# Moving the scans of the first 32 tokens ahead of the last projection, and five banks for the products of the last 32

### Which function is being tuned?

```python
x = x + xattn(layernorm(x), ctx)          # 16 heads of 64, softmax over 1601 keys, @ Wo + bo
x = x + ssm(layernorm(x))                 # 64 tokens, 256 channels, 64 states
x = x + ffn(layernorm(x))                 # 256 x 256, both operands quantized to FP6 in blocks of 32

# the middle of ssm, token by token (xn: RMS norm; dt: softplus of a projection)
dA = exp(dt[..., None] * A)
h = dA * h + dt[..., None] * b[:, None, :] * xn[..., None]
y = einsum('mdn,mn->md', h, c)            # then (y + xn * D) @ out_proj.T
```

### Which lines change?

All eight scans of part 0, their `u` and their gates now stand ahead of the projection of part LAST; all of part 0's reductions stand behind it. For that, `u` 1 goes to bank 0 and `u` 2 to bank 3, with waits of their own. The `u` of part LAST go round five banks in place of three. The transposes of the FFN weight go to bank 1 and stand before the last attention projection, `rows` moves behind the last `u` and half of it behind `y_proj`, and `mean` (in bank 3) moves behind the variance of the FFN's norm. Part LAST's reductions run in order of number. The core of the diff:

```diff
-    fw_ps, c_ps, out_ps, var_ps, fT_ps = bank[3], bank[4], bank[5], bank[6], bank[1]
-    mean_ps = bank[0][0:NQ, 3 * P:3 * P + 1]
-    u_ps = [[misc if i == 0 else bank[3] if i % 2 else bank[6] for i in range(NCH[0])],
-            [(misc, bank[6], bank[3])[i % 3] for i in range(NCH[LAST])]]
+    fw_ps, c_ps, out_ps, var_ps, fT_ps = bank[1], bank[4], bank[5], bank[6], bank[1]
+    mean_ps = bank[3][0:NQ, 0:1]
+    U_BANKS = 5
+    u_ps = [[misc, bank[0]] + [bank[3] if i % 2 or i == 2 else bank[6] for i in range(2, NCH[0])],
+            [(misc, bank[6], bank[3], bank[4], bank[5])[i % U_BANKS] for i in range(NCH[LAST])]]
...
 # GpSimd: gates 6 and 7 of part 0 before part LAST's work
-            for i in range(6):
+            for i in range(NCH[0]):
                 tail(0, "gate", i)
...
-            tail(0, "gate", 6)
             tail(LAST, "seed", 1)
...
-            tail(0, "gate", 7)
...
 # ScalarE: the copy of the FFN weight
+            tail(LAST, "fw", 0)
             tail(LAST, "square", 0)
...
-            tail(LAST, "fw", 0)
             tail(LAST, "ffn_quant", 0)
...
 # VectorE
             tail(0, "scan", 1)
             low_of_group(TILES - 1, 0)
+            tail(0, "scan", 2)
             low_of_group(TILES - 1, 1)
...
-            tail(0, "scan", 2)
             tail(0, "scan", 3)
+            tail(0, "scan", 4)
             for k in range(3):
                 normalize_o(TILES - 1, k)
-            tail(0, "scan", 4)
             add_out(TILES - 2)
+            tail(0, "scan", 5)
+            tail(0, "scan", 6)
             add_out(TILES - 1)
-            tail(0, "scan", 5)
+            tail(0, "scan", 7)
             for name in ("project", "b_low", "rs", "dt_bias", "dt", "dtx"):
                 tail(LAST, name, 0)
...
-            tail(0, "scan", 6)
-            tail(LAST, "scan", 0)
-            tail(0, "scan", 7)
-            tail(LAST, "scan", 1)
-            tail(LAST, "scan", 2)
-            tail(LAST, "scan", 3)
-            tail(LAST, "scan", 4)
-            tail(LAST, "mean", 0)
-            for i in range(5, 8):
+            for i in range(NCH[LAST]):
                 tail(LAST, "scan", i)
...
             tail(LAST, "ffn_quant", 0)
+            tail(LAST, "mean", 0)
             tail(LAST, "ffn_out", 0)
...
 # TensorE: waits of u of part LAST
-                        pe.wait_ge(s_scan[0], NCH[0] - 2 if i == 0 else NCH[0] - 1 if i == 1 else NCH[0])
+                        pe.wait_ge(s_scan[0], NCH[0])
                         pe.wait_ge(s_xD[p], 1)
-                        wait(pe, s_scan[p], i - 2)
+                        wait(pe, s_scan[p], i + 1 - U_BANKS)
...
 # TensorE: order behind the last scores
+            tail(0, "u", 1)
             transpose_group(last, 0)
-            tail(0, "u", 1)
             pv_group(last - 1, 3)
+            tail(0, "u", 2)
             for g in range(1, NG):
                 transpose_group(last, g)
             pv_group(last, 0)
-            tail(0, "u", 2)
             tail(0, "u", 3)
             pv_group(last, 1)
-            pv_group(last, 2)
             transpose_o(last - 1)
             tail(0, "u", 4)
+            pv_group(last, 2)
+            project_v(last - 1)
             pv_group(last, 3)
-            project_v(last - 1)
-            tail(0, "reduce", 0)
+            project_out(last - 1)
+            tail(0, "u", 5)
             transpose_o(last)
-            project_out(last - 1)
+            tail(0, "u", 6)
+            tail(LAST, "fw", 0)
             project_v(last)
-            tail(0, "u", 5)
-            tail(0, "u", 6)
-            tail(0, "reduce", 1)
+            tail(0, "u", 7)
             project_out(last)
             tail(LAST, "project", 0)
-            tail(0, "u", 7)
-            tail(0, "reduce", 2)
-            tail(LAST, "rows", 0)
-            tail(0, "reduce", 3)
+            for i in range(4):
+                tail(0, "reduce", i)
             tail(LAST, "dtx_cols", 0)
             tail(0, "reduce", 4)
             tail(0, "reduce", 5)
-            for i in range(4):
+            for i in range(U_BANKS):
                 tail(LAST, "u", i)
-            tail(LAST, "mean", 0)
-            tail(LAST, "u", 4)
+            tail(0, "reduce", 6)
             tail(LAST, "u", 5)
-            tail(0, "reduce", 6)
             tail(LAST, "u", 6)
             tail(0, "reduce", 7)
             tail(LAST, "u", 7)
-            tail(LAST, "fw", 0)
-            for i in (0, 1, 4, 2, 5, 3, 6, 7):
+            tail(LAST, "rows", 0)
+            for i in (0, 1, 2, 3, 4, 5, 6, 7):
                 tail(LAST, "reduce", i)
             tail(LAST, "y_proj", 0)
             tail(LAST, "ffn_quant", 0)
+            tail(LAST, "mean", 0)
             tail(LAST, "ffn_transpose", 0)
```

More of the change, by code:

```diff
@@ L1088, in tail @@
                     dve.wait_ge(s_mean, 1)
-                    mark(dve.tensor_tensor(out_mean[:], mean_ps, xmv[:, 0:1], ALU.add))
+                    link(dve.tensor_tensor(out_mean[:], mean_ps, xmv[:, 0:1], ALU.add))
                 if name == "y":
@@ L1287, in transpose_group @@
                     wait(pe, s_ptL, NG * t + g - 1)
+                if t == TILES - 1 and g == 2:
+                    pe.wait_ge(s_scan[0], 2)
                 for k in range(n):
@@ L1393, in tail @@
                     pe.wait_ge(s_fwq, QUANT_OPS)
-                    pe.wait_ge(s_scan[LAST], 6)
+                    pe.wait_ge(s_ptL, NG * TILES)
                     for k in range(4):
@@ L1399, in tail @@
                 if name == "rows":
-                    pe.wait_ge(s_bL, NP)
+                    pe.wait_ge(s_scan[LAST], 4)
                     for h in range(2):
                         pe.matmul(c_ps[NQ * h:NQ * h + NQ, 0:HW], rc[:, h, :], ident[:], start=True, stop=False)
-                        pe.matmul(out_ps[0:NQ, HW * h:HW * h + HW], rc[:, h, :], ident[:], start=h == 0, stop=False)
                 if name == "mean":
-                    pe.wait_ge(s_dxL, NP)
+                    pe.wait_ge(s_y, NP)
                     for m in range(PAIRS):
@@ L1423, in tail @@
                         if i == 1:
+                            pe.wait_ge(s_exp, NG * (TILES - 1) + 1)
+                        if i == 2:
                             pe.wait_ge(s_exp, NG * TILES)
-                        if i == 2:
+                        if i == 3:
+                            pe.wait_ge(s_scan[0], 3)
+                        if i == 4:
                             pe.wait_ge(s_o, TILES - 1)
-                        wait(pe, s_scan[0], i - 1)
+                        if i >= 5:
+                            pe.wait_ge(s_scan[0], i - 1)
                     else:
-                        pe.wait_ge(s_scan[0], NCH[0] - 2 if i == 0 else NCH[0] - 1 if i == 1 else NCH[0])
+                        pe.wait_ge(s_scan[0], NCH[0])
                         pe.wait_ge(s_xD[p], 1)
-                        wait(pe, s_scan[p], i - 2)
+                        wait(pe, s_scan[p], i + 1 - U_BANKS)
                     u = pe.matmul(u_ps[p][i][:], dtx_cols[p][:, P * h:P * h + P], b_diag[p][g], start=True, stop=p < LAST)
@@ L1443, in tail @@
                     if p < LAST and i == 0:
-                        pe.wait_ge(s_ptL, NG * TILES)
+                        pe.wait_ge(s_wdT, 1)
                     if p == LAST and i == half[0]:
@@ L1464, in tail @@
                     last.then_inc(s_yp, 1)
+                    for h in range(2):
+                        pe.matmul(out_ps[0:NQ, HW * h:HW * h + HW], rc[:, h, :], ident[:], start=h == 0, stop=False)
                     for h in range(2):
```

### What did one profiled run look like?

The page is one execution under the profiler, slowest core; times in us unless marked ns, Lnnn a source line. Parts: engine busy times, 40 slices in busy tenths (PEclk is TensorE's granted clock), DMA queues, the critical chain, the costliest instruction groups (busy, mean ns, idle before and its releaser), DMA issues.

```text
span 166.5 us, 3492 instructions; the slowest of 8 cores (163.5 to 166.5 us)
## 1 busy us (share of the span) xinstructions
PE 144.1 (87%) x969; PEld 128.6 (77%) x969; DVE 94.6 (57%) x214; ACT 76.5 (46%) x217; POOL 61.8 (37%) x87
## 2 busy tenths in 40 slices
PE   5842999899999999999999997889989959999423
PEld 5732898799898999999999995878987748897210
DVE  1263654769448439467537277177545696492541
ACT  3133068866547644543453764771225769110010
POOL 4055034660400300000207399934419999500000
PEclk9965599999999999999999999999996985599975
DMA  3999999700000000000006200000003400000000
GB/s 85 210 291 307 316 289 237 151 0 0 4 0 0 6 0 4 4 0 0 4 0 168 86 4 0 2 2 0 4 0 90 168 2 0 0 0 0 4 4 16
DMA packets 6289, 10.23 MB, mean 61 GB/s; under 512 B 925, under 2 KB 3902, under 8 KB 6142
## 3 DMA queue, kind: packets, MB, share of 16 engines
q1 hardware_dynamic: 6270, 10.00, 21.7%
HBM read 9.92 MB, written 0.08 MB: 60 GB/s over the span
## 4 chain that ended last, share of the span: by engine, by line
PE 70%; issue 7%; DMA 5%; DVE 5%; ACT 4%; POOL 3%; SPq 3%; POOLq 0%; DVEq 0%; ACTq 0%
PE bank L1450 11%; PE bank L1309 9%; PE bank L1290 6%; DMA decay<-wq 5%; PE bank L1311 4%; PE bank L1432 4%; PE bank L1271 4%; PE bank L1280 3%; PE bank L1274 3%; PE bank L1281 3%; PE bank L1277 3%; PE bank L1360 3%; POOL decay L414 2%; PE bank L1343 2%; PE bank L1346 2%
## 5 line engine op out<-in xcount | busy, mean ns | idle before, releaser
L1309 PE MATMUL bank<-rows,ptH 128*128 128x386 f32 (+1 forms) x104 | 33.7, 376 | 1.0 <-DVE qpL L946 0.7
L722 ACT ACTIVATE ptH<-bank 128x384 fp32r<-128x384 f32 (+1 forms) x32 | 16.4, 518 | 21.8 <-PE bank L1290 21.8
L1311 PE MATMUL bank<-rows,ptL 128*128 128x194 f32 (+1 forms) x104 | 26.3, 253 | 0.0
L960 DVE TENSOR_REDUCE cmax<-bank 128x1 f32<-128x384 f32 (+2 forms) x32 | 18.1, 566 | 13.5 <-PE bank L1281 13.4
L971 DVE TENSOR_TENSOR ptL<-bank,ptH 128x384 fp32r<-128x384 f32 (+1 forms) x32 | 18.7, 587 | 11.7 <-ACT ptH L722 11.5
L1077 DVE TENSOR_TENSOR_SCAN state<-decay,bank 128x512 f32<-128x512 f32 x16 | 18.9, 1209 | 6.0 <-PE bank L1435 3.9
L1309 PEld LDWEIGHTS bank<-rows,ptH 128*128 128x128 f32 (+1 forms) x104 | 19.6, 189 | 1.5 <-issue 1.5
L1311 PEld LDWEIGHTS bank<-rows,ptL 128*128 128x128 f32 (+1 forms) x104 | 19.9, 191 | 0.1
L1450 PE MATMUL bank<-decay,ident 128*128 128x256 f32 x64 | 19.1, 440 | 0.0
L714 ACT ACTIVATE prob<-bank,nmax 128x384 f32<-128x384 f32 (+2 forms) x32 | 17.3, 593 | 0.7 <-DVE nmax L964 0.6
L1290 PE MATMUL bank<-ident,prob 128*128 128x128 f32 (+1 forms) x104 | 16.6, 276 | 0.0
(11 more groups left out here) (245 smaller groups left out, 276.6 us busy)
## 6 DMA issues: line engine op xcount, KB each, us to landing
decay<-wq SPq DMA_DIRECT2D x4, 256.0 KB, 8.5
decay<-wk SPq DMA_DIRECT2D x4, 256.0 KB, 8.9
wo_s<-wo SPq DMA_DIRECT2D x1, 1024.0 KB, 8.6
bcr<-bc_scratch SPq DMA_DIRECT2D x2, 512.0 KB, 4.4
ct<-bc_scratch SPq DMA_DIRECT2D x2, 512.0 KB, 4.5
state<-ctxT SPq DMA_DIRECT2D x4, 192.0 KB, 6.5
bcr<-ctx SPq DMA_DIRECT2D x2, 288.0 KB, 10.0
state<-ctxT SPq DMA_DIRECT2D x2, 256.0 KB, 5.6
```

The source lines that it names most:

```text
L722: act.activation(ptH[i % PT_BUFS][:, 0:n, :], pt_of(t, g)[:, 0:n * P].rearrange("p (n q) -> p n q", n=n), ACT.Copy).then_inc(s_ptH, 1)
L960: ins = dve.tensor_reduce(cmax[:, t % 2, c:c + 1], bank[c][:, 0:n], AX.X, ALU.max)
L1309: pe.matmul(o_of(t)[:, 0:RW], ptH[i % PT_BUFS][0:m, k, :], rows[0:m, k0 + k, :], start=k0 + k == 0, stop=False)
L1311: last = pe.matmul(o_of(t)[:, 0:RH], ptL[i % PT_BUFS][0:m, k, :], rows[0:m, k0 + k, 0:RH], start=False, stop=k0 + k == KT - 1)
```

### What were the times without the change?

| what | before |
|---|---|
| time, median of 3 runs | 167.36 us (167.36 to 167.53) |
| the profiled execution's own time | 168.09 us |
| its span on the slowest core (core 0) | 166.5 us |
| spans of the eight cores | 163.5 to 166.5 us |
| mean granted TensorE clock, core 0 (others) | 0.909 (0.918 to 0.928) |
| TensorE / VectorE / ScalarE / GpSimd busy | 87% / 57% / 46% / 37% of the span |
| chain that ended last: TensorE's share | 70% |

### Did it help?

Change in run time: -3.0%.

The changed kernel took 162.87 us, median of four runs (161.69 to 163.47), against 167.44 us (167.36 to 167.71): a ratio of 0.970, 95% interval 0.964 to 0.976. The profiled execution took 162.5 us, its span is 160.9 us on the slowest core (core 1), and the eight spans are 158.3 to 160.9 us. Some executions of any of these kernels fall into a slower state of the chip; ratios are taken over the others, and the profiles with three banks and with five banks alone were taken in that state.

A forecast was written before the change was run, and what follows sets the result against it. The prediction saw the kernel's end as a relay of VectorE scans and TensorE, with scans idle for shared banks. Its sum, 3.7 + 1.2 + 0.3 - 1.0 - 0.7 = 3.5 us saved, gave 163.9 us, range 161.3 to 167.0.

The forecast's parts named there:

- The product for scan i waits for scan i-2 to give its bank back: Scans of the second 32 tokens: waits of 1.37, 1.02 and 1.34 us for three shared banks; five banks save 3.7 us.
- One scan less among the last eight: Last eight scans: one scan of the first part no longer stands among them, saving 1.2 us.
- FFN transposes and an earlier start: In front of the last reductions: the FFN transposes (0.93 us) leave the path, overlapping the earlier start; counted as 0.3 us.
- The mean costs nothing in its new place: Final quantization: the late mean lies in TensorE's idle time there and adds no time.
- First scan later by 1.0 us: Behind the last projection: four first-part reductions instead of two delay the transposes feeding the first scan by about 1.0 us.
- ScalarE's decays hold the last scan by 0.7 us: End of the scans: ScalarE's late decays hold the last scan back by perhaps another 0.7 us.
- The rival, the lower clock on the last reductions: Lower clock on four or five of the last eight reductions, 1.0 us each: about 168.0 us; slower by over 0.2%: 0.16.

### Why was the prediction right, and where it was not?

The main cause of the 4.6 us is TensorE's clock during the last 32 tokens' scans. Before, TensorE idled 1.91 us in front of the third product `u` and then ran at a granted clock of 0.50, the lower of its two levels, for most of the eight scans. After, hardly any idle time is left there (0.04 us in 9.23 us on the slowest core) and the clock is 1.00 on all eight cores. Two runs show it: the kernel before with useless matmuls put into that idle time, and nothing else changed, took 165.0 us instead of 167.6 us; and the changed kernel with three banks took 168.3 us, but 163.25 us once its short waits for banks were filled with useless matmuls.

- *Time and direction.* 163.9 us (161.3 to 167.0) was forecast, 162.87 us measured. The direction and the place, the stretch of the last eight scans, were right. That the sum came within 1.1 us is partly luck: on the slowest cores the delay of the first scan cost 2.3 us more than forecast, and the shorter last reductions (2.1 us more than forecast), the shorter end of the attention (1.06 us) and a hold by ScalarE that did not come (0.7 us) made up for it.
- *"The product for scan i waits for scan i-2 to give its bank back", and hence 3.7 us from five banks.* The waits of 1.37, 1.02 and 1.34 us did go, but this step named the wrong cause. With three banks a product needs the scan three before it, and that had long ended. The products behind these waits stood in TensorE's own queue, behind the mean (1.87 us) and two reductions (2.05 us each at the lower clock); their banks were free. Five banks put alone into the kernel before took 168.3 us, no gain: one product still waited 1.76 us for the last scan of the first 32 tokens, and the clock fell behind that wait and, in the execution that was profiled, stayed low into the last reductions (9.44 us from the end of the last scan to the last sum, on one core), which took what the shorter waits gave. Three banks in the changed order took 168.3 us too: waits of 0.46 and 0.51 us came back, the clock fell behind them on seven of eight cores, and on the eighth, at 1.00, the scans took 9.24 us, as with five. Both parts of the change are needed: the new order takes away the wait of 1.91 us, and the five banks those of 0.46 and 0.51 us.
- *One scan less among the last eight, 1.2 us.* Right: with the 3.7 us of waits it makes 4.9 us, and the stage fell from 14.23 to 9.23 us.
- *FFN transposes and an earlier start, 0.3 us.* Too small: from the end of the last scan to the last sum the time fell from 7.53 to 5.17 us, 2.4 us. At the upper clock TensorE is through with its products while the scans still run, and starts on the last reductions earlier.
- *The mean costs nothing in its new place.* Right. What the prediction left out is that it cost something in the old one: moved alone, it brought 1.4 us.
- *First scan later by 1.0 us, for the reductions put behind the last projection.* The mis-sized term. It was 3.3 us on the slowest cores (9.93 to 13.22 us from the last attention output to the first scan). The prediction counted the reductions, with a clock of 0.62 from the slowest core of before; five of its eight cores ran that stretch at 1.00. After the change the clock fell to 0.50 there on all eight cores. On the slowest it fell during the last attention projection, at 119.9 us, and stayed low until 130 us, so that TensorE came to the transposes that feed the first scan 2.8 us after their operand was ready. On two cores it was low for little more than 3 us, and there the first scan came 10.74 us after the last attention output, where the forecast would have it. With two of the reductions put back ahead of the projection, the clock held 1.00 from 115 to 128 us on all eight cores, which points to the thinner end of the attention as the reason.
- *The attention's end.* Left out of the sum; without the two reductions it was 1.06 us shorter.
- *ScalarE's decays hold the last scan by 0.7 us.* Not seen on the slowest core; on one other the last scan waited 0.20 us for them. The mechanism is real, but the late first scan hid it: with two reductions put back ahead of the projection, the last scan waited 1.26 us for ScalarE on the cores whose first scan came early, 9.3 us after the last attention output.
- *The rival, the lower clock on the last reductions (168.0 us).* It did not come true in the changed kernel, where they ran at 1.00. But a lower clock is what decides: with three banks it came one stage earlier, on the scans and the products, and that kernel took 168.3 us.

The Trainium skill agrees as far as it goes. The Trainium skill, "TensorE: Matmul & The Clock Gate", section "A second HAM failure mode: psum-queue depth-cycling", tells of a kernel in which TensorE idled briefly between groups of matmuls as it went round its PSUM banks, so that the clock swung between its two levels. The three banks' waits of 0.46 and 0.51 us with a clock of 0.50 behind them, on seven of eight cores, show the same here. The section "What's actually happening" of that page of the Trainium skill says that activity releases the throttle; the filled waits, at 1.00, agree.

What stays open: why the same idle time is followed by the lower clock on some cores and not on others. With two reductions put back ahead of the projection all eight cores idled 2.05 us, and three of them ran the scans at 0.50.

### What carries over to other kernels?

When a stretch shows a lower granted clock, read what TensorE did just before it fell: a wait that is worth one or two microseconds by itself can cost several in what follows, and the rows that look expensive (reductions of 2 us, late products) are then its consequence. Before freeing buffers or reordering to shorten such a stretch, fill the idle time with matmuls that nobody reads: one cheap run tells whether the wait or the clock is the cost (here the filling took 3.70 us for a wait of 1.91 us and held a scan back by 1.26 us, and the run was still faster). And price a move at both ends: work taken out of one stage also leaves that stage with less to keep the clock up, and the slowest of eight cores decides the time.

### What did the runs show of the hardware that was not expected?

- Work added to TensorE made a kernel faster: 3.70 us of matmuls without use took 167.6 us to 165.0 us.
- Waits of 0.46 and 0.51 us were enough: TensorE's clock fell to 0.50 behind them on seven of eight cores, though TensorE was busy in most of the rest (2.53 of 3.50 us from 133.5 to 137 us on core 1).
- Once fallen, the clock stayed at 0.50 for several microseconds of unbroken work: on the same core TensorE was busy for the whole of 138 to 142 us, at 0.50.
- The same program in the same execution differs from core to core: with three banks one core took 158.7 us, the others 163.5 us and more; where two reductions went back ahead of the projection, five took 158.6 to 158.8 us and three 162.8 us and more.
